# Layer 0 of a feature-crossing tower: products in place of squared sums in five of 32 units

### What does this kernel compute?

```
for W in (W0, W1, W2):
    xk = relu(einsum('bmd,bhd,mhk->bkd', x0, xk, W))
    outs.append(sum(xk, axis=2))
z = concatenate(outs, axis=1)
h = relu(concatenate([z, dense_ctx], axis=1) @ W_top1 + b_top1)
h = relu(h @ W_top2 + b_top2)
y = h @ W_top3
```

### What does the change do?

In units (0,4), (0,6), (0,8), (0,10) and (0,12), called chosen below, layer 0 has no sums and no squares of sums. SP loads one more tile of x0 rotated otherwise, the partners (128x512, 256 KB), into the last quarter of `pair_squares`; ScalarE copies it to a bank of `sums_ps`; VectorE multiplies the four steps of block 0 with it in one instruction of 128x2048, whose output overwrites `pair_squares`. Every pair of fields stands once among these products. TensorE's five steps stay, with other weights (`w0p_sb`, `w0p_diag`), which three more loads and one more addition make at the start. In thread 1's layer 2 of the same unit numbers GpSimd makes the pair of steps 4 and 5, which was VectorE's. The semaphore counts follow.

```diff
+PARTNER, PARTNER_APART = 4, 12
+BY_PRODUCTS = frozenset((0, j) for j in range(4, 14, 2))
...
-    return {1: (6,), 2: ((3, 7), (5,))[c]}[layer]
+    return {1: (6,), 2: ((3, 7), (2, 5) if (0, j) in BY_PRODUCTS else (5,))[c]}[layer]
...
+def pairs_slot(c, j):
+    return begin(c, j) + 6
+def squares_before(c, j):
+    return sum(1 if (d, n) in BY_PRODUCTS else 3 for n in range(j + 1) for d in range(THREADS) if (n, d) < (j, c))
...
-            works.append((sum_slot(c, j) + 0.5, "sums", c, j + 1, 0, 0))
+            if (c, j + 1) not in BY_PRODUCTS:
+                works.append((sum_slot(c, j) + 0.5, "sums", c, j + 1, 0, 0))
...
+        if (c, j + 1) in BY_PRODUCTS:
+            works.append((pairs_slot(c, j), "pairs", c, j + 1, 0, 0, 0))
...
             works.append((at + 30, "block", c, j + 2, 0))
+            if (c, j + 2) in BY_PRODUCTS:
+                works.append((at + 32, "partners", c, j + 2, 0))
             works.append((at + 34, "block", c, j + 2, 1))
...
+            def load_partners(c, j):
+                rows = rows_of(c, j)
+                sp.wait_ge(layer0_done[c], j)
+                sp.dma_start(partner_steps(c),
+                             bass.AP(rows.tensor, rows.offset + PARTNER * COLS,
+                                     [[COLS, FIELDS], [PARTNER_APART * COLS, Q], [1, COLS]])).then_inc(partners_loaded[c], 16)
...
+            sp.dma_start(w0p_sb[:], w0_near).then_inc(pair_weights, 16)
+            sp.dma_start(w0f_sb, w0_far).then_inc(pair_weights, 16)
+            sp.dma_start(w0p_diag[:], w0_diag).then_inc(pair_weights, 16)
...
             pool.wait_ge(w0_summed, 1)
+
+            pool.wait_ge(w0_added, 2)
...
+                if (c, j) in BY_PRODUCTS:
+                    act.wait_ge(partners_loaded[c], 16 * (products_before(c, j) + 1))
+
+                    act.wait_ge(squares_made, squares_before(c, j))
+                    nc.scalar.copy(sums_ps[:, 0, :], partner_steps(c)).then_inc(partners_placed[c], 1)
+                    act.wait_ge(layer0_done[c], j)
...
+            def pairs(c, j):
+                wait_first_step(dve, c, j)
+                wait_block(dve, c, j, 0)
+                dve.wait_ge(partners_placed[c], products_before(c, j) + 1)
+
+                dve.wait_ge(layer0_done[c], j)
+                nc.vector.tensor_tensor(
+                    pair_squares[:, c],
+                    x0_step(c, j, 1, 0, SUM_TILES).rearrange("p (s n) -> p s n", n=COLS),
+                    sums_ps[:, 0, :].unsqueeze(1).broadcast_to([P, SUM_TILES, COLS]),
+                    ALU.mult).then_inc(pairs_made[c], 1)
...
+            dve.wait_ge(pair_weights, 48)
+            nc.vector.tensor_tensor(w0p_sb[:], w0p_sb[:], w0f_sb, ALU.add).then_inc(w0_added, 1)
...
+                if by_products and i == 0:
+                    pe.wait_ge(pairs_made[c], products_before(c, j) + 1)
+                if by_products and i == SUM_TILES:
+                    pe.wait_ge(squares_made, squares_before(c, j) + 1)
...
-            pe.wait_ge(w0_added, 2)
+            pe.wait_ge(w0_added, 3)
```

More of the change, by code:

```diff
@@ L118, in dve_groups, with sums_before, products_before, squares_of_sums @@
     return [(i, 2) for i in range(0, STEPS, 2) if not by_pool(c, j, layer, i)]
+def pairs_slot(c, j):
+    return begin(c, j) + 6
+def squares_before(c, j):
+    return sum(1 if (d, n) in BY_PRODUCTS else 3 for n in range(j + 1) for d in range(THREADS) if (n, d) < (j, c))
+def sums_before(c, j):
+    return sum(4 * ((d, n) not in BY_PRODUCTS) for n in range(j + 1) for d in range(THREADS) if (n, d) < (j, c))
+def products_before(c, j):
+    return sum((c, n) in BY_PRODUCTS for n in range(j))
+def squares_of_sums(c, j):
+    return 0 if (c, j) in BY_PRODUCTS else squares_before(c, j) + 1
 def mlp_plan():
@@ L230, in cin_tower @@
 def cin_tower(nc, dense_ctx, ids, base, table, w_top1, b_top1, w_top2, b_top2, w_top3,
-              w0_ab, w0_ba, w0_diag, in_pair, of_field, w1, w2, ident, out):
+              w0_ab, w0_ba, w0_diag, w0_near, w0_far, in_pair, of_field, w1, w2, ident, out):
     with ExitStack() as ctx:
@@ L258, in cin_tower @@
         w0d_sb = sb("w0d_sb", [P, HK])
+        w0p_sb = sb("w0p_sb", [P, SUM_TILES, HK])
+        w0p_diag = sb("w0p_diag", [P, HK])
         in_pair_sb = sb("in_pair_sb", [P, P])
@@ L430, in _ @@
                     stage(c, j)
+                elif work == "partners":
+                    load_partners(c, j)
                 elif work == "block":
@@ L601, in _ @@
                     product(c, j, layer, i, width)
+                elif work == "pairs":
+                    pairs(c, j)
                 else:
@@ L607, in sums @@
             def sums(c, j):
-                n = sum_number(c, j)
                 wait_first_step(pe, c, j)
-                if n:
-                    pe.wait_ge(squares_made, 3 * n)
+                if squares_before(c, j):
+                    pe.wait_ge(squares_made, squares_before(c, j))
+                for d in range(THREADS):
+                    if products_before(d, j + (d < c)):
+                        pe.wait_ge(pairs_made[d], products_before(d, j + (d < c)))
                 if c == 0 and j > 1:
@@ L744 @@
         arrays[name] = tiles
+    m, t, q = np.meshgrid(np.arange(FIELDS), np.arange(SUM_TILES), np.arange(Q), indexing="ij")
+    near, far = (m + Q_APART * q + t) % FIELDS, (m + PARTNER + PARTNER_APART * q) % FIELDS
+    twice = ((far - near) % FIELDS == FIELDS // 2) & (near > far)
+    for name, (first, second) in (("w0_near", (near, far)), ("w0_far", (far, near))):
+        tiles = np.where(twice[..., None], np.float32(0), w0[first, second])
+        arrays[name] = tiles.transpose(0, 2, 1, 3).reshape(P, SUM_TILES, HK)
     arrays["of_field"] = np.zeros((P, SUM_TILES, P), np.float32)
```

55 lines of the change are left out of this document (31 added, 24 removed).

### Where does the old version spend its time?

One profiled execution on the slowest core, in us unless ns is written; L12 is line 12 of the kernel. 1 busy time (PEld: TensorE's weight loads), 2 busy tenths in 40 slices (PEclk: granted clock), 3 DMA queues, 4 the chain that ended last, 5 costly groups with the idle time before them and its releaser, 6 DMA issues.

```text
span 629.0 us, 8379 instructions
## 1 busy us (share of the span) xinstructions
PE 606.1 (96%) x2884; PEld 210.1 (33%) x2884; DVE 514.3 (82%) x454; ACT 322.1 (51%) x539; POOL 444.0 (71%) x346
## 2 busy tenths in 40 slices
PE   2788999999999999999999999999999999999998
PEld 1522333333333333333333333333333333333354
DVE  0058499999989998999999998999899998888600
ACT  1225546564636465564556463646546455643554
POOL 6777577878787878788787878787887876456400
PEclk9998999999999999999999999999999999999999
DMA  4886877877776768777678777677776767750000
GB/s 128 288 286 219 285 253 259 284 254 281 268 264 215 281 235 266 262 247 259 235 280 282 277 245 256 221 278 266 254 258 248 263 246 279 268 160 35 1 0 1
DMA packets 45199, 144.49 MB, mean 230 GB/s; under 512 B 9619, under 2 KB 24085, under 8 KB 32870
## 3 DMA queue, kind: packets, MB, share of 16 engines
q1 hardware_dynamic: 36966, 141.85, 62.3%
q0 software_dynamic: 8192, 2.11, 3.1%
HBM read 139.21 MB, written 4.72 MB: 229 GB/s over the span
## 4 chain that ended last, share of the span: by engine, by line
PE 95%; ACT 2%; DMA 1%; SPq 1%; DVE 1%; issue 0%; DVEq 0%
PE acc L658 68%; PE acc L650 13%; PE x_ps L624 5%; PE x_ps L691 2%; PE sums_ps L691 2%; PE acc L636 2%; DMA w_sb<-in_w 1%; PE acc L710 1%; ACT x_ps L520 1%; DVE dve_ring L579 1%; PE sums_ps L698 1%; PE acc L638 0%; ACT pair_squares L501 0%; PE sums_ps L705 0%; PE sums_ps L624 0%
## 5 line engine op out<-in xcount | busy, mean ns | idle before, releaser
L579 DVE TENSOR_TENSOR dve_ring<-x_wide,x_ps 128x1024 f32<-128x1024 f32 x428 | 488.2, 1212 | 62.1 <-issue 39.5
L658 PE MATMUL acc<-dve_ring,w_sb 128*64 128x512 f32 x1712 | 492.2, 595 | 5.8 <-DVE dve_ring L579 5.8
L460 POOL DMA_INDIRECT gathered<-in_table,idx x256 | 243.9, 953 | 69.6 <-issue 63.6
L472 POOL TENSOR_TENSOR pool_ring<-x_wide,x_sb 128x1024 f32<-128x1024 f32 x84 | 199.1, 2379 | 81.4 <-ACT x_sb L529 48.3
L658 PEld LDWEIGHTS acc<-dve_ring,w_sb 128*64 128x64 f32 x1712 | 155.1, 137 | 294.7 <-issue 273.4
L650 PE MATMUL acc<-pool_ring,w_sb 128*64 128x512 f32 x336 | 139.5, 592 | 0.0
L636 PE MATMUL acc<-pair_squares,w_sb 128*64 128x512 f32 x256 | 115.7, 592 | 2.4 <-ACT pair_squares L501 2.4
L520 ACT ACTIVATE x_ps<-acc 64x512 f32<-64x512 f32 x128 | 73.0, 570 | 77.9 <-PE acc L658 64.4
L524 ACT ACTIVATE layer_out<-acc 64x512 f32<-64x512 f32 x96 | 56.5, 588 | 60.3 <-PE acc L658 35.8
L501 ACT ACTIVATE pair_squares<-x_ps 128x1024 f32<-128x1024 f32 x32 | 32.8, 1026 | 98.3 <-PE sums_ps L624 98.3
L529 ACT COPY x_sb<-layer_out 64x512 f32<-64x512 f32 x128 | 79.0, 617 | 3.6
(11 more groups left out here) (36 smaller groups left out, 131.3 us busy)
## 6 DMA issues: line engine op xcount, KB each, us to landing
x_wide<-x_rows SPq DMA_DIRECT2D x96, 1024.0 KB, 7.8
x_wide<-x_rows SPq DMA_DIRECT2D x32, 768.0 KB, 5.6
x_wide<-x_rows SPq DMA_DIRECT2D x32, 256.0 KB
gathered<-in_table,idx POOLq DMA_INDIRECT x256, 5.4
x_rows<-gathered SPq DMA_DIRECT2D x32, 128.0 KB, 2.3
w_sb<-in_w SPq DMA_DIRECT2D x2, 512.0 KB, 5.1
x_rows<-gathered SPq DMA_DIRECT2D x32, 16.0 KB, 2.6
x_wide<-in_W_top SPq DMA_DIRECT2D x1, 512.0 KB, 6.4
```

Of the source, the lines that this page charges most:

```text
L460: pool.indirect_dma_start(gathered[:, c, j % 2, e * DIM:(e + 1) * DIM], None, table, bass.IndirectOffsetOnAxis(ap=idx[:, unit, e:e + 1], a ...
L472: nc.gpsimd.tensor_tensor(pool_ring[:, c], x0_step(c, j, layer, 2 * d, 2).rearrange("p (s n) -> p s n", n=COLS), x_sb[:, layer - 1, c, :]. ...
L579: nc.vector.tensor_tensor(dve_ring[:, c, slot:slot + width, :], x0_step(c, j, layer, i, width).rearrange("p (s n) -> p s n", n=COLS), x_ps ...
L658: done = nc.tensor.matmul(a, w, dve_ring[:, c, n % DVE_RING + i - at, :], start=first, stop=last)
```

### How long did it take before?

| | |
|---|---|
| time, median of 3 runs | 630.33 us (628.41 to 632.88) |
| the profiled execution | 630.75 us |
| its span (first to last instruction) | 629.0 us |
| TensorE busy | 606.1 us, 96% |
| VectorE busy | 514.3 us, 82% |
| GpSimd busy | 444.0 us, 71% |
| ScalarE busy | 322.1 us, 51% |
| granted clock of TensorE | 0.997 of full speed |

### What was expected?

TensorE, busy 606.1 of 629.0 us, was taken as the bound. Gains of 4.72 us in four later units and 0.05 in the first, less 0.2 for thin leads, gave 4.6 and a forecast of 625.7 us, range 623.0 to 630.6.

### Faster or slower?

Run time went down by 0.83%.

The changed kernel takes 625.73 us, the median of 19 runs (623.82 to 628.71); 19 runs of the kernel before beside them have a median of 630.33 (628.41 to 633.54). The ratio, estimated from all runs and not the quotient of the two medians, is 0.9917, with a 95% interval of 0.9899 to 0.9934. The prediction was 625.7. The profiled execution took 625.80 us, its span is 624.0.

The account below looks back on a forecast made before the run.

Parts of the forecast that it names:

- The ceiling: TensorE: five groups of sums matmuls go, 1.22 us each with the restart, 6.1 us at most.
- The pairs: VectorE: each new 128x2048 product takes 2.20 us, between 2.18 and 2.26.
- The later units: Four chosen units after the first: VectorE 1.07 us late, TensorE waits 0.04, 1.18 us gained each, 4.72 together.
- the least lead: Smallest workable time from a VectorE product's end to TensorE's start, taken as 0.14 us from the first product.
- The first unit: Unit (0,4): no product moved off VectorE ahead of it, 2.20 us late, TensorE waits 1.17, 0.05 us gained.
- The carry-over: VectorE's lateness: the 2.25 us left fit into 2.35 us of idle time, so nothing passes on to next units.
- GpSimd: Its delayed products run from 220.8 to 225.6; TensorE wants the second at 225.81, a lead of about 0.2 us.
- The partners: SP's load lands between 217.0 and 220.0, ScalarE's copy ends by 220.7, VectorE needs it at 221.7: cover 1 to 4 us.
- The signs: Profile after: TensorE 95% or more of chain, pairs 2.2 to 2.3 us, period 67.2, waits near 0.1, first some 1.2.
- That TensorE keeps all: Rival: VectorE's new form and TensorE's needs fit better than counted, all 6.1 us go, 624.2 us; chance 0.10.
- That VectorE takes it back: Rival, shared with GpSimd: carried lateness or a slipped-in gather costs about 1.1 us per later unit, 630.1 us; chance 0.17.
- The slower one (late partners): Rival: VectorE waits for the copy, each microsecond costs TensorE one in five units; 3 us late gives 640.7; chance 0.07.

Follow-up runs that it names:

- e4: Changed kernel without VectorE's pairs instruction and without GpSimd's extra steps 4 and 5, partners still loaded and copied: 623.58 us, ratio to before 0.9887.
- e3: Changed kernel with steps 4 and 5 moved to GpSimd also in unit 2 of thread 1: 624.37 us, ratio to before 0.9906.
- e8: Changed kernel with six chosen units, (0,4) to (0,14), GpSimd taking steps 4 and 5 two units ahead of each: 623.65 us, ratio to before 0.9878.
- e1: Changed kernel, but VectorE keeps its product of steps 4 and 5 in thread 1's layer 2: 631.14 us, ratio to before 1.0012.
- e7: Changed kernel with thirteen chosen units, (0,2) to (0,14), GpSimd taking steps 4 and 5 two units ahead: 625.38 us, ratio to before 0.9922.
- e9: Changed kernel with the partners' load issued behind block 1 of the same unit instead of ahead: 625.29 us, ratio to before 0.9930.
- e10: Changed kernel with the partners' load issued behind block 1 and one more 1024 KB block of thread 1: 639.34 us, ratio to before 1.0125.

### Why was the prediction right?

**The ceiling** (6.1 us, 1.22 a group) stood: e4 measures 6.10, e3 6.11, and the repeating pattern is shorter by 1.22. By the Trainium skill (TensorE: Matmul & The Clock Gate, Measured speedup vs the span model) the estimate was 1.12 a group; the runs have 1.22, so the measurement decides, and the restart of 0.15 belongs to the price.

**The pairs** (2.20 us on VectorE, 2.18 to 2.26) take 2.19 between starts and record 2.28. The estimate of 2.26 by the Trainium skill (VectorE: DVE Perf Modes, The TRN2 errata — SBUF-src ops pay a fixed extra latency per instruction) lies close to the recorded time, 0.07 above the one that counts, since the next product starts before the recorded end.

**The later units** (1.18 each) gained 1.22. The term that was mis-sized is the least lead: between a product's end and TensorE's start it is 0.04 to 0.05 us, as the row at 157.92 shows, not 0.14. With it 2.39 - 1.07 - 1.22 = 0.10 is left at thread 0's product, above 0.05: nothing is lost. The timelines of (0,6) agree: that product, the third behind the pairs, ends at 227.35, and its step starts at 227.45; thread 1's product behind the reduce keeps 0.15. The 0.2 us taken off for thin leads was not needed either. These are the 0.4 us between the 4.6 of the forecast and the 4.98 measured; the medians, 4.60 apart, can't tell the two. That the median met the forecast to 0.03 us is luck, with runs of one kernel 5 us apart.

**The first unit** (0.05 gained, 1.17 lost) gained 0.09 and lost 1.13. With the right least lead the wait is 2.20 + 1.22 + 0.05 - 2.39 = 1.08; the step that follows a wait takes 0.05 us longer (0.64 instead of 0.59 recorded), and 1.08 + 0.05 = 1.13. It is the place that the prediction named, thread 0's step 14. TensorE's timeline of the changed kernel, the three matmuls that run at 160.76:

```profile
160.23 1.07 PE L744 MATMUL acc<-dve_ring,w_sb 128*64 128x512 f32 x3
```

The first of them is that step, at 160.23. VectorE's third product behind the pairs starts at 158.96 and ends at 160.17; the thread's matmul before, from GpSimd's ring, begins at 159.31, so that the step could have come at 159.74. The wait at 157.96 is thus only the first of three in this unit: the other two, here and at 163.61 behind the reduce, stand in no record of waits, because the other thread's matmuls fill the time. e3 confirms the cause: with relief the unit gains 1.22.

**The carry-over** (2.25 us into 2.35 of idle time) came out: 0.16 us is left of the two pieces, and four units in a row keep 1.22.

**GpSimd** was to make the product behind the new one from 220.8 and end its next at 225.6; the rows have 220.90 and 220.90 + 4.72 = 225.62. TensorE's step follows at 225.74, a lead of 0.12 instead of 0.2.

**The partners** were to land between 217.0 and 220.0 and to be copied by 220.7 with VectorE at 221.7: 217.87, 218.46 and 221.68.

**The signs.** The period of 67.18 and the pairs of 2.28 us came as named. TensorE's share of the chain came out at 93%, not 95% or more, by the stretch of the first unit; its waits show 0.4 us there instead of 1.2, for the reason just given, and none in the other four. The start can't be judged: the sums of (1,3) stand at 132.31 before and 132.34 after, but executions differ there by more than the 0.3 us allowed for it.

**The rivals.** That TensorE keeps all needs relief for the first unit, which e3 and e8 gave it. That VectorE takes it back is what e1 does in every unit, by the lateness named, and not by carrying it on. e7 gives much of its gain back too, but by which engine is open. The slower one (late partners) was made in e9 and e10: its place and its price hold, a microsecond a unit for each microsecond that VectorE waits, until the clock falls and adds to it. What stays open is how much of 0.16 us of idle time an execution may lose before units are given back; none of the profiles here shows it.

### What carries over to other kernels?

Where one engine is busy all the time, work moved off it is gained in full as long as the engine that takes it over keeps its tightest result ahead; so reckon in leads at that one place, not in busy shares, and take off the receiving engine, ahead of the place, what the lead there does not cover (here one product of 1.13 us against the 2.20 put on it was enough). Each half was worth almost nothing alone (0.48 and 0.00 us), both together 4.98. Then try the same relief at the edge of the pattern: the unit without it lost nearly all of its gain, and giving it some was worth another 1.1 us.

### What did the runs show that I had not expected?

**The profiled executions differ by up to 5.5 us at the start.** The sums of (1,3), ahead of which the kernels of the table do practically the same, stand at 130.31 us in e3, 130.53 in e9, 132.34 in the changed kernel and 135.85 in e1. In the chain of e9 the 22 matmuls behind the first product take 1.69 us less than in the changed kernel (11.32, at 30.58):

```profile
30.57 9.63 PE acc L744 x22
```

The stretch of e9 to be held against that of the changed kernel (columns as in the earlier trace rows):

```profile
30.00:36.00 6.00, 5.43 (x13) 1.83 (x14) 6.00 (x7) 0.88 (x2) 4.48 (x6) 1.00 0.42 136
```

The granted clock is 1.00 here and 0.72 there, with the engine as busy. In e1 the warm-up is what differs (the chain of e1):

```profile
18.97 6.11 PE acc L796 x32
```

It starts 1.46 us later than in the changed kernel (the weights come 0.33 later, and the matmuls between them and the warm-up take 1.13 longer), and takes 6.11 us instead of 3.63: together 3.94 us, where e1 is 3.51 behind at (1,3). The warm-up's matmuls begin 0.213 us apart in e1 up to 23.99 and 0.112 apart behind; in the changed kernel they are 0.112 apart from the second on. The Trainium skill (TensorE: Matmul & The Clock Gate, Part 1: The HAM clock gate) says that how many of a kernel's first matmuls are slow differs from run to run; the warm-ups of 3.63, 4.88 and 6.11 us agree. The granted clock does not show it here: it reads 1.00 in all three warm-ups. That the same makes the 5 us between the fastest and the slowest runs is argued from the profiled executions alone.

**The clock fell behind two of the five stops of e10**: 0.59 and 0.62 behind 2.10 and 3.54 us of standing still, for 1.2 and 0.8 us more, and 1.00 behind 1.34, 1.60 and 1.82. This is one profiled execution; that the length of the stop decides is read from these five alone.
